# Staging gather indices for two batches at a time on GpSimd

**Profile.** The page is one execution under the profiler, slowest core; times in us unless marked ns, Lnnn a source line. Parts: engine busy times, 40 slices in busy tenths (PEclk is TensorE's granted clock), DMA queues, the critical chain, the costliest instruction groups (busy, mean ns, idle before and its releaser), DMA issues.

```text
span 7106.3 us, 100710 instructions
## 1 busy us (share of the span) xinstructions
PE 4563.9 (64%) x17172; PEld 3064.9 (43%) x17173; DVE 4512.9 (64%) x11642; ACT 1770.7 (25%) x4933; POOL 4531.0 (64%) x4940
## 2 busy tenths in 40 slices
PE   3555556867777777784666667567667635555556
PEld 1333334444444444463444444344444423433433
DVE  5555555558988988874666666655555564544446
ACT  0000000523333333342344333433333340000004
POOL 5777776145555555516777776377777737777771
PEclk7777777878887887896777777777777767777776
DMA  3333334378888888845444445244444453333334
GB/s 80 105 105 105 105 105 101 108 242 291 288 293 291 290 294 288 283 130 150 129 129 129 128 128 103 89 128 127 127 132 127 125 133 105 104 105 104 105 104 90
DMA packets 499024, 1083.92 MB, mean 153 GB/s; under 512 B 105385, under 2 KB 296492, under 8 KB 491469
## 3 DMA queue, kind: packets, MB, share of 16 engines
q0 software_dynamic: 240064, 696.46, 35.3%
q1 hardware_dynamic: 258603, 384.24, 16.2%
HBM read 1010.63 MB, written 71.05 MB: 152 GB/s over the span
## 4 chain that ended last, share of the span: by engine, by line
PE 32%; POOL 19%; issue 19%; DVE 17%; DVEq 5%; DMA 4%; ACT 2%; POOLq 0%; SPq 0%; ACTq 0%
POOL ring L685 19%; PE bank L929 19%; DVE acc L1367 5%; PE bank L974 3%; DVE aux L1429 2%; DVE ring L1509 2%; PE bank L1156 2%; DMA ring<-g_t,stage 2%; PE bank L987 2%; DVE ohc L1373 1%; PE bank L1109 1%; DVE sc L1419 1%; DVEq L1479 1%; DMA aux<-q_t 1%; DVEq L1367 1%
## 5 line engine op out<-in xcount | busy, mean ns | idle before, releaser
L929 PE MATMUL bank<-ring,ohc 128*128 128x256 f32 (+3 forms) x8800 | 3083.3, 508 | 1366.0 <-DMA ring<-xs_t,stage 403.4
L929 PEld LDWEIGHTS bank<-ring,ohc 128*128 128x128 f32 x8800 | 2080.2, 251 | 2213.2 <-issue 1033.5
L1367 DVE TENSOR_TENSOR acc<-acc,bank 128x256 f32 (+3 forms) x4400 | 1855.2, 422 | 1515.8 <-PE bank L929 1374.1
L685 POOL DMA_INDIRECT ring<-g_t,stage x1760 | 1782.0, 1013 | 522.0 <-issue 470.3
L685 POOL DMA_INDIRECT ring<-kv_t,stage x880 | 863.4, 981 | 665.8 <-PE bank L929 419.5
L685 POOL DMA_INDIRECT ring<-in_x,stage x880 | 837.1, 951 | 274.4 <-issue 257.5
L685 POOL DMA_INDIRECT ring<-xs_t,stage x880 | 836.7, 951 | 261.0 <-issue 258.0
L744 ACT ACTIVATE ohc<-iota,rel_c 128x128 f32<-128x128 f32 x1760 | 558.0, 388 | 238.9 <-PE bank L929 238.7
L793 ACT ACTIVATE aux<-bank 128x512 f32<-128x512 f32 (+1 forms) x26 | 14.9, 572 | 2231.0 <-PE bank L1098 2231.0
L765 ACT ACTIVATE cl<-cl 128x1 f32<-128x1 f32 (+3 forms) x111 | 22.5, 203 | 2186.4 <-DVE mx L1502 2186.4
L1509 DVE TENSOR_TENSOR ring<-ring 128x1024 f32<-128x1024 f32 (+1 forms) x550 | 554.6, 1009 | 9.5
(11 more groups left out here) (274 smaller groups left out, 4058.4 us busy)
## 6 DMA issues: line engine op xcount, KB each, us to landing
aux<-q_t SPq DMA_DIRECT2D x880, 192.0 KB, 5.0
aux<-relb_t SPq DMA_DIRECT2D x56, 1024.0 KB
relx<-relb_t SPq DMA_DIRECT2D x55, 512.0 KB
ring<-g_t,stage POOLq DMA_INDIRECT x1760, 2.8
x<-ring SPq DMA_DIRECT2D x21, 896.0 KB, 4.3
ring<-x SPq DMA_DIRECT2D x21, 896.0 KB, 9.4
mk<-mk SPq DMA_DIRECT2D x445, 32.1 KB
ring<-in_x,stage POOLq DMA_INDIRECT x880, 2.8
```

Source lines behind the costliest of these rows:

```text
L685: g_.indirect_dma_start(out=rings[L][:, slot, 0:W], out_offset=None, in_=table[L][:, :], in_offset=bass.IndirectOffsetOnAxis(ap=stage[:, s ...
L929: return mm(agp[k % 4][:, 0:width], ohc[:, hot, :], rg[:, slot, vo:vo + width], start=True, stop=True)
L1367: tt(win, win, agp[k % 4][:, 0:width], ALU.add).then_inc(p["added"], 1)
```

**Old kernel.**

| what | before |
|---|---|
| time, median of 3 | 7100.49 us (7100.11 to 7103.28) |
| the profiled execution | 7108.26 us |
| its span | 7106.3 us |
| GpSimd (POOL) busy | 4531.0 us, 64% of the span |
| TensorE (PE) busy | 4563.9 us, 64% |
| VectorE (DVE) busy | 4512.9 us, 64% |
| chain that ended last: PE / POOL / issue / DVE | 32% / 19% / 19% / 17% |

**Computes.**

```python
# layer 0: weighted sum over edges
out = segment_sum(edge_weight[:, None] * (x @ hamilton)[src], dst)
# layer 1: attention of 8 heads; k and v are read at src, q at dst
sim = einsum('hed,hed->eh', q[:, dst], k[:, src]) * scale
agg = segment_sum(softmax_by_dst(sim) * v[:, src], dst)
# layer 2: two graph attentions (4 heads, then 1)
h = relu(layernorm(segment_sum(alpha1 * h1[src], dst) + b1))
out = segment_sum(alpha2 * h2[src], dst) + b2
# layer 3: graph convolution over the edges and a loop of each node
out = segment_sum((x @ W.T)[src] * norm[:, None], dst) + b
# each layer: x = layernorm(x + activation(out))
```

**Modification.** The copy moves 32 columns (two batches) where it moved 16, and it stands behind the last gather of every second batch; before, it stood ahead of the first gather of each batch and fetched the indices of the next one. The ring waits of both sets stand ahead of it. The count of copies per pass goes from 56 to 28. The first gather of each batch waits for `staged` as before, with the new counts.

```diff
 def staged(L):
-    return (NB + 1) * L
+    return (1 + NB // 2) * L
...
-                g_.tensor_copy(stage[:, 0, :], src_c[:, 0:G]).then_inc(p["staged"], 1)
+                def place(at_, first):
+
+                    g_.tensor_copy(stage[:, at_:at_ + 2, :].rearrange("p s g -> p (s g)"),
+                                   src_c[:, ds(first, 2 * G)]).then_inc(p["staged"], 1)
+                place(0, 0)
 
                 def gathers(i, s):
 
-                    if AHEAD[L] > 2:
-                        for f in range(4):
-                            f += (s + 1) % 4 * 4
-                            pool.wait_ge(s_ring[f], i * 64 + ((s + 1) // 4 * 64 + ring_base(L, f)))
-                        pool.nop(nofuse=True)
-                    g_.tensor_copy(stage[:, (s + 1) % 4, :], src_c[:, ds(i * (4 * G) + (s + 1) * G, G)])\
-                        .then_inc(p["staged"], 1)
                     for g in range(4):
 
                         pool.wait_ge(p["agg"], i * (4 * G) + (s * G + 4 * g + 4))
                         if g == 0:
-                            pool.wait_ge(p["staged"], i * 4 + (s + 1 + staged(L)))
+                            pool.wait_ge(p["staged"], i * 2 + (s // 2 + 1 + staged(L)))
                         pool.nop(nofuse=True)
...
                                 .then_inc(s_ring[slot // 4], 16)
+                    if s % 2 == 1:
+                        if AHEAD[L] > 2:
+                            for f in range(8):
+                                f = (f + 4 * s + 4) % 16
+                                pool.wait_ge(s_ring[f], i * 64 + ((s + 1) // 4 * 64 + ring_base(L, f)))
+                            pool.nop(nofuse=True)
+                        place((s + 1) % 4, i * (4 * G) + (s + 1) * G)
                 four_batches(pool, L, gathers)
```

**Effect.** New time over old: 1.007, so slower.

| | before | after |
|---|---|---|
| time, median | 7100.3 us (6 runs, 7095.22 to 7103.28) | 7149.17 us (6 runs, 7142.77 to 7155.16) |
| ratio after / before | | 1.007, 95% interval 1.0059 to 1.008 |
| span of the profiled execution | 7106.3 us | 7149.0 us |
| GpSimd busy | 4531.0 us | 4488.0 us |

A forecast was written before the change was run, and what follows sets the result against it. The prediction took GpSimd to set the end of four of the five passes. It added 0.46 us per pair, 27 pairs in each of four passes, +50 us, and forecast 7148 us, range 7122 to 7164 us.

The forecast's parts named there:

- In passes 0, 2, 3 and 4 GpSimd has no slack: Gathers from in_x, g_t and xs_t: GpSimd's lost time lengthens these passes; in pass 1 (kv_t) the copy costs nothing.
- The order that the start of a pass shows: At every second batch the first gather waits for the copy right ahead, starting 0.90 us after it and taking 0.99 us.
- The way to the other side: In the loop the gather follows the copy after 0.30 us; time stays about 7102 us; chance 0.10 for within 0.2%.
- +0.46 us per pair of batches: In four passes, 27 pairs each: 0.64 us for the exposed copy against 0.18 us for two copies before, +50 us.
- Nothing else changes: Whole kernel: the forecast's sum holds only the copy's cost in four passes, +50 us, and nothing for pass 1.
- The waits ahead of the copy: Eight ring waits should pass while the last gather runs; a 32-column copy may take a little longer than 0.20 us.

The follow-up runs named there:

- all three experiments: The changed kernel with its copy four gathers ahead (7091.11 us) or one gather ahead (7098.81 us); the kernel before with one-batch copies behind each batch (7255.68 us).

**Why the prediction was right about the slowdown, and what it left out.**

The main cause: GpSimd sets the pace of four of the five edge passes, and the change made its queue, which hands the engine its instructions in order, stop for its own copy. Before, the indices of a batch were copied a batch ahead, so the copy was long done when a gather read it. The change puts the copy directly in front of its first reader. The queue then stands still until the copy has ended, and the gather starts only 0.76 us after that; the view of the trace after has this at 104 places, 79.5 us in all, where the kernel before had 3.6 us at the five starts of the passes. With that same wide copy moved four gathers ahead of its reader the kernel took 7091.11 us, against 7111.01 us for the kernel before on the same chip; with copies of one batch, each right in front of its reader, it took 7255.68 us there.

Point by point:

- *In passes 0, 2, 3 and 4 GpSimd has no slack, so what it loses lengthens the pass; in pass 1 the copy falls into a wait.* Right: the four passes grew by 12.1, 14.4, 9.5 and 12.1 us, and pass 1 by 2.1 us.
- *The order that the start of a pass shows, copy, wait, gather, repeats at every second batch.* Right in the outcome: the start of a pass had idle time of 0.70 us in the trace before, and the loop now has 0.76 us. The way to the other side, a wait that belongs to the start alone, is ruled out by the 104 waits. But the start was misread as a gather held by the copy right ahead of it. By the count it waits for, the gather there waits only for the earlier copy, that of its own batch, which in pass 4 had ended 1.16 us before the gather started. Its wait was met as soon as the queue came to it, and the gather still started only 0.7 us later. What both places share, and what the price goes with in these rows, is that no gather was running when the wait was passed.
- *+0.46 us per pair of batches.* Too small: the gather starts 0.99 us after the copy starts, not 0.90, and takes 0.97 us. Against 0.30 and 0.95 us that is 0.71 us in place of the 0.64 us reckoned, so a pair pays 0.71 - 0.18 = 0.53 us, or 57 us in four passes. The sum was also not carried through: 7100 us and 50 us make 7150 us, and the forecast says 7148; for the way to the other side, 0.04 us at 27 pairs in four passes make 7105 us, where it says 7102.
- *Nothing else changes (the sum has no other term).* This step failed, with effects of some microseconds in both directions that left the total near the forecast. A gather's median is 946 ns where it was 949, which takes 2.6 us from a pass of 880. Three times in pass 4 the second gather behind a copy starts after 0.89 us in place of 0.30, which adds 1.8 us. Outside the passes the profiled execution is 7.5 us shorter; some 1.5 us of that are the shorter starts of the passes, and the rest is not shown to be the change's, as these stretches differ by 6.3 us between two of the other kernels, whose passes start alike. In pass 4, 27 x 0.53 - 2.6 + 1.8 = 13.5 us, against 12.1 us measured.
- *The waits ahead of the copy, for older gathers to land, cost nothing, and 32 columns take a little longer than 16.* Right: the copy starts as the last gather ends, with eight such waits in front of it or with none, and takes 0.22 to 0.23 us.

So the total of 7148 us, against 7149.17 us measured, comes from a cause that was right, a cost per pair that was sized some 13% too low, and small gains that nobody had reckoned. With the cost per pair at its right size the sum would have given some 7157 us, so that the forecast came this near is in part luck.

That a queue works its instructions in order does not spare it this wait. In the Trainium skill, GPSIMD Engine Reference, section 2.1 (Instruction dispatch), an instruction that writes is said to be complete only when its data has landed in SBUF, and a wait for the semaphore of the earlier GpSimd instruction is called for, as between two engines, where the later one reads partitions that another core of GpSimd wrote. No run here left the wait out. The trace after shows that the completion itself is quick: the semaphore of the copy is raised 0.01 us after the copy ends. The cost lies behind the wait. From its end to the start of the next gather it is 0.70 to 0.75 us at the 112 places behind a copy in the four passes, and the same 0.70 us at 79 places in pass 1 where the queue had stopped for TensorE. Where the gather behind a copy did not have to wait for it, it started 0.16 us after the copy's end. What GpSimd does in the 0.70 us the profile does not show.

**What to carry to other kernels.**

Before merging two small operations into one, look at what they cost where they stand. A copy that is issued a step ahead of its reader cost GpSimd 0.09 us here, so leaving out 27 of them in each of four passes is worth some 10 us (an estimate from that price), while one copy next to its reader cost 0.71 us. Keep at least one long instruction between a producer and its consumer on the same engine; one gather of 0.95 us was enough here. A wait that ended while the engine still had gathers to run cost nothing (the next gather followed after the usual 0.30 us); here a wait at which the queue had stopped cost 0.7 us beyond its own length, whether it was for a copy or for TensorE. The start of a loop can show what an exposed wait costs in the trace before the change, as it did here; look up which instruction the wait is for.

**What was not expected of the hardware.**

- A second gather behind an exposed copy now and then starts 0.6 us late. In pass 4 of the changed kernel it happened three times, 285.7 us apart, which is every seventh copy; with a copy behind each batch seven times in a pass, 145 us apart, which is again every seventh. With the copy one or four gathers ahead of its reader, no gather of passes 2 to 4 had it. The view puts it down to "issue"; what it is stays open.
- The gathers are 3 ns shorter (median 946 or 947 ns against 949) in all three experiments as well as in the change. Why is open, too.
- Halving the copies was worth more than their 0.09 us each, which make 2.4 us in a pass: with the wide copy four gathers ahead of its reader, pass 2 alone became 11.8 us shorter than in the kernel before, and passes 3 and 4 became 4.8 and 5.9 us shorter. The 3 ns of each gather are 2.6 us of that. In pass 2 a copy that meets a VectorE multiplication of two SBUF inputs takes about 0.75 us, and 11 copies took so long where 18 did in the kernel before.
